# Residual rows through DRAM, first tiles in their place, and adj*x half a chunk later in a four-layer graph network on one Trainium2 core

## The chip, the core and the metric

The kernel runs on one core of a Trainium2 chip. The metric is the device time of one execution in microseconds (us). The engines are TensorE (PE, matrix products), VectorE (DVE), ScalarE (ACT), GpSimd (POOL) and SyncE (SP, which issues all DMAs here). Each has its own instruction stream and they meet only at semaphores: `wait_ge(s, n)` stops an engine's stream until the semaphore has reached n, `then_inc` raises it when an instruction is done.

## The reference

Four layers are applied to x (4096 rows of 128), each followed by a residual sum and a layer norm over the 128 columns:

```
x = _layernorm(x + _L0_gnn_ref(x, adj, ...))    # dinv*(adj+I)*dinv @ standardized(x @ W.T + b)
x = _layernorm(x + _L1_gnn_ref(x, adj, ...))    # softmax over neighbours of x@H_v, times x
x = _layernorm(x + _L2_gnn_ref(x, adj, ...))    # weights(adj) @ (x @ W + B)
x = _layernorm(x + _L3_gnn_ref(x, adj, ...))

# _L3_gnn_ref
h = relu(adj @ x @ gcn_w + gcn_b); h = layernorm(h) * ln_g + ln_b
xz = h @ w_in;  xc, z = xz[:, :256], xz[:, 256:]
u = silu(conv4(xc) + conv_b);  dbc = u @ w_xp          # dt (8), B (16), C (16)
dt = softplus(dbc[:, :8] @ w_dt + b_dt);  dA = exp(dt * A);  dBu = dt * B * u
state = dA * state + dBu;  ys = state @ C              # over 4096 rows, 256 channels, 16 states
return ((ys + u * D_skip) * silu(z)) @ w_out
```

adj is 4096 x 4096, of zeros and ones, about 0.8% of them ones.

## The kernel before, in words

**Front (`front()`, 0 to 557 us).** adj is read once from DRAM in 128 pieces of 512 KB, turned into 0/1, transposed by PE and kept as fp8 in the 128 KB per partition tile `big` (view `at8`). Float32 operands of the products are split into three bf16 parts (tiles `z1`, `z2`), so that three fast products give one exact one. Layer 0 is computed in eight groups of 512 rows (`entry`, accumulators `acc(k)`). For each group k, ACT copies the sum out (`turned_out(k)`, L605), PE turns it back (`back(k)`, L484), DVE adds it to the rows and takes their statistics (`rows_in`), POOL forms the reciprocal spread, ACT norms the rows (`norm(k)`, L569) and DVE takes their layer 1 score (`score(k)`, L761). After four groups have scores, their spread is reduced over the partitions on POOL (L401), which gives the shift of the softmax; ACT then computes the first weights (`weight(0)`, L612), DVE splits them (`weight_columns(0)`, `weighted(0)`, `rest_of(0)`) and ACT rounds the parts (`parts(0)`, L619). In ACT's program `weight(0)` stands ahead of `turned_out(6)`, and in DVE's `weight_columns(0)` and `weighted(0)` ahead of `score(5)`. PE then runs the layer 1 products (`neighbours`, L524, 1024 matmuls), which start once the first parts of z2 are there. Layer 2's weights are all zero for this adj; what is left of it, a second norm, is folded into the statistics of layer 1. The first 84 of the 96 matmuls of adj*x for layer 3's first 512 rows follow.

**Last layer (`fast_mamba()`, 557 us to the end).** The 4096 rows are cut into NC = 8 chunks of 512 and each chunk into S = 16 turns, one for each state; turn t is state n = t % 16 of chunk c = t // 16. In a turn:

- ACT computes two decays exp(dt*A) (`act_main`, L1776) and later keeps the last column of each scan as the next chunk's start (`act_keep`, L1758).
- POOL multiplies dt*u by B (`pool_main`, L1818), for half of the states (`POOL_C`) also the state by C two turns later (L1826).
- DVE runs the two scans (`dve_scan`, L1865) and for the other states the product with C (L1872).
- PE adds the products up over the states (`pe_sum`, L1664): a DVE product one turn later, a POOL product three turns later.
- SP fetches the rows of B and C, spread over the partitions, from the DRAM tensor `bc_rows`, three buffers each.

Work pairs (`w_pairs`) carry dt*u*B and the products; a pair is used again when PE has summed it. There are four pairs in chunk 0 and six afterwards.

The preparation of chunk k stands in the turns of chunk k-1 by three tables (`PE_STEPS`, `ACT_STEPS`, `DVE_STEPS`: step, turn counted from the start of chunk k-1, negative ones in chunk k-2). Its steps are: adj*x (96 matmuls, `pe_ax`, L907), copied out by ACT (`ax`, L1685); `h` (PE: bias L1611 and gcn_w L1614; ACT: relu L1690); `stats` (DVE L1831) and POOL's norm (L1789 to L1794); `hn` (ACT L1694); `hT` (PE L1620, ACT L1700); `z0`, `z1`, `x0`, `x1`, `dbc`, `dt0`, `dt1` (PE, each through the one bank PB, each copied out by ACT before the next); then the softplus as `exp`, `p`, `ln` on ACT (L1734, L1740, L1747) and `a`, `bc` on DVE (L1846, L1852, L1854), and dt*u on POOL (L1802). The chunk before last is gated (`dve_gate`, L1879, L1882), projected (`pe_out`, L1675), added to the residual and normed (`dve_out`, L1888; `act_out`, L1782) and stored. For chunk 0 the same steps stand in front of the turns with pieces of adj*x between them.

**Where tiles lie.** `region(k)` is the part of `big` that holds adj's rows of chunk k; it is free when adj*x of chunk k is done. Chunk k's tiles (u, dt, z, dt*u, stage) lie in `region(k + 1)`, so that ACT's first copy of chunk k waits until adj*x of chunk k+1 is done:

```
def own(k):
    v = region(k + 1 if k + 1 < NC else 2)
...
if i == 0 and k + 1 < NC:
    act.wait_ge(m["ax_ps"], k + 2)
```

The residual x stays in `xs` to the end. In the loop adj*x of chunk c+3 is computed in turns 9 to 15 of chunk c, 12 matmuls each, the last 12 in turn 0 of the next chunk, and copied out by ACT in turn 1. In front of the loop adj*x of chunks 1 and 2 is computed whole.

## Time and profile before

| | |
|---|---|
| time, median of 3 runs | 1180.6 us (1180.17 to 1182.0) |
| profiled execution | 1187.2 us, its span 1185.2 us |
| PE busy | 1032.6 us (87%) |
| DVE busy | 822.2 us (69%) |
| ACT busy | 589.9 us (50%) |
| POOL busy | 555.1 us (47%), nearly all of it after 619 us |
| granted TensorE clock, mean | 0.929 |
| DMA | 141.18 MB, mean 119 GB/s |

The span runs from the first to the last instruction; 2.0 us of the profiled execution lie around it. An engine that is busy half of the span can still set the time of a stage: POOL has next to nothing to do in the front and hardly a pause in the last layer. In the timeline rows below, the columns are start us, busy us, engine, line, operation, destination<-source, count; in brackets the idle time before it and what ended it. A float32 matmul stands there as two records (x2), bf16 and fp8 ones as one.

### The profile page before, as it was taken

What the parts mean: (1) busy time and instruction counts of PE and PEld (TensorE: products, weight loads), DVE (VectorE), ACT (ScalarE), POOL (GpSimd) and SP (SyncE); (2) the same over time, 40 slices, a digit from 0 to 9 for tenths busy, and PEclk for the clock granted to TensorE, in tenths of its full rate; (3) what the DMA queues carried; (4) which work ended last, traced back from release to release, by engine and by line L of the source; (5) the groups of instructions that cost most, each with busy time, mean ns of one, the idle gap of its engine ahead of it and who ended that gap; (6) DMA issues with size and microseconds to landing.
All of it is one profiled execution on the core that took longest, in us unless ns stands there. A gap on an engine that the chain in (4) does not pass through costs nothing.

```text
span 1185.2 us, 14517 instructions
## 1 busy us (share of the span) xinstructions
PE 1032.6 (87%) x4822; PEld 521.9 (44%) x4822; DVE 822.2 (69%) x1402; ACT 589.9 (50%) x1206; POOL 555.1 (47%) x551
## 2 busy tenths in 40 slices
PE   4786789999979999999987889999999999687573
PEld 3454455554435555554433343434444343333231
DVE  4768889991176654442017678988978888898984
ACT  3557777880034111111155647666575766666541
POOL 0000000000031000000008889989898998999992
PEclk9676789999989999999997999999999999888887
DMA  8748888970000000000012333433433443444441
GB/s 277 236 143 281 286 287 287 320 243 1 1 1 10 1 1 1 1 1 19 1 47 97 120 114 124 145 116 127 121 139 116 139 135 111 131 142 149 134 128 34
DMA packets 64384, 141.18 MB, mean 119 GB/s; under 512 B 8745, under 2 KB 13617, under 8 KB 64305
## 3 DMA queue, kind: packets, MB, share of 16 engines
q1 hardware_dynamic: 64304, 140.22, 36.0%
q8 instruction: 39, 0.64, 0.2%
q14 instruction: 41, 0.33, 0.1%
HBM read 137.57 MB, written 2.62 MB: 118 GB/s over the span
## 4 chain that ended last, share of the span: by engine, by line
PE 25%; POOL 14%; issue 9%; DVE 2%; ACT 1%; POOLq 0%; ACTq 0%; DVEq 0%
PE bank L1664 10%; PE bank L907 9%; POOL z L1818 6%; POOL z L1826 3%; POOL big L1818 2%; PE bank L1634 2%; POOL big L1826 1%; PE bank L1649 1%; DVE bank L1865 1%; POOL big L1802 1%; PE bank L1640 1%; PE bank L1675 1%; DVE z L1872 1%; POOL mst L1792 1%; PE bank L1614 1%
## 5 line engine op out<-in xcount | busy, mean ns | idle before, releaser
L1818 POOL TENSOR_TENSOR z<-big 128x512 f32<-128x512 f32 x184 | 230.4, 1294 | 11.4 <-PE bank L1664 11.0
L1664 PE MATMUL bank<-z,ident 128*128 128x512 f32 x368 | 189.4, 648 | 40.2 <-DVE z L1872 34.4
L1776 ACT ACTIVATE bank<-big,alog 128x512 f32<-128x512 f32 x256 | 166.5, 685 | 40.1 <-DVE big L1854 24.1
L907 PE MATMUL bank<-big,z 128*128 128x512 fp8e4 x768 | 174.7, 381 | 1.0 <-PEq L312 1.0
L524 PE MATMUL bank<-z,big 128*128 128x388 bf16 x1024 | 169.5, 327 | 0.0
L475 PE MATMUL bank<-big,z 128*128 128x512 fp8e4 x672 | 163.8, 390 | 0.1
L579 ACT ACTIVATE z<-z 128x1024 f32<-128x1024 uint32 x128 | 134.7, 1054 | 41.1 <-DVE q_mem L660 40.9
L1865 DVE TENSOR_TENSOR_SCAN bank<-bank,state,z 128x512 f32<-128x512 f32 x94 | 116.8, 1282 | 42.7 <-POOL z L1818 17.7
L731 DVE CAST big<-bank 128x1024 fp8e4<-128x1024 bf16 x96 | 117.0, 1220 | 32.3 <-PE bank L499 31.0
L1664 PEld LDWEIGHTS bank<-z,ident 128*128 128x128 f32 x368 | 72.8, 204 | 135.1 <-issue 60.2
L524 PEld LDWEIGHTS bank<-z,big 128*128 128x128 fp8e4 x1024 | 99.1, 97 | 69.9
L499 PE MATMUL bank<-ident_bf,q_mem 128*128 128x128 bf16 x1024 | 92.3, 244 | 39.5 <-DVE q_mem L660 39.1
L907 PEld LDWEIGHTS bank<-big,z 128*128 128x128 bf16 x768 | 74.4, 98 | 100.5 <-issue 21.3
L1865 DVE TENSOR_TENSOR_SCAN z<-bank,state,z 128x512 f32<-128x512 f32 x90 | 110.6, 1269 | 11.4 <-issue 5.2
L1826 POOL TENSOR_TENSOR z<-z,big 128x512 f32<-128x512 f32 x90 | 113.6, 1298 | 9.2 <-ACT state L1758 9.1
L389 POOL TENSOR_TENSOR dinv<-deg,neg_half 128x4 f32<-128x4 f32 x8 | 10.8, 1344 | 217.1 <-DVE deg L696 217.1
L499 PEld LDWEIGHTS bank<-ident_bf,q_mem 128*128 128x128 bf16 x1024 | 75.4, 110 | 74.0 <-DVE q_mem L660 57.4
L475 PEld LDWEIGHTS bank<-big,z 128*128 128x128 bf16 x672 | 64.6, 100 | 65.8 <-issue 6.1
L1818 POOL TENSOR_TENSOR big<-big 128x512 f32<-128x512 f32 x72 | 90.6, 1298 | 0.2
L660 DVE TENSOR_SCALAR q_mem<-z 128x1024 bf16<-128x1024 f32 x128 | 85.4, 683 | 3.4 <-PE bank L499 2.5
L1664 PE MATMUL bank<-big,ident 128*128 128x512 f32 x144 | 73.9, 641 | 15.8 <-DVE big L1872 15.8
L409 POOL TENSOR_TENSOR st_b<-miss,neg_half 128x4 f32<-128x4 f32 x8 | 8.1, 1015 | 141.0 <-DVE miss L886 141.0
(210 smaller groups left out, 1280.5 us busy)
## 6 DMA issues: line engine op xcount, KB each, us to landing
z<-in_adj_dram SPq DMA_DIRECT2D x128, 512.0 KB, 4.8
big<-bc_rows SPq DMA_DIRECT2D x256, 256.0 KB, 3.4
out_dram<-q_mem SPq DMA_DIRECT2D x8, 256.0 KB, 2.5
z<-in_L_gnn_conv_w_dram SPq DMA_DIRECT2D x1, 512.0 KB, 3.7
bc_rows<-big SPq DMA_DIRECT2D x8, 64.0 KB, 3.0
win<-in_L_gnn_w_in_dram SPq DMA_DIRECT2D x1, 256.0 KB, 2.6
wout<-in_L_gnn_w_out_dram SPq DMA_DIRECT2D x1, 128.0 KB
...
```

The lines of the kernel that those rows point to most:

```text
L475: last = nc.tensor.matmul(acc(k)[:, :], z, at8[:, 4 * k:4 * k + 4, jb, :], start=(jb == 0 and part == 0), stop=(jb == T - 1 and part == 2))
L499: last = nc.tensor.transpose(bank[p % 2][:, :].bitcast(BF16)[:, b * P:(b + 1) * P], q01[:, p % 2, b * P:(b + 1) * P], ident_bf[:, :])
L524: last = nc.tensor.matmul(row_bank(r)[:, 0:ZW], at8[:, r, jb, :], z2[:, jb, 0:ZW], start=(jb == 0), stop=(jb == T - 1))
L579: nc.scalar.activation(a, a.bitcast(U32), ACT.Copy, scale=2.0 ** -23, accum_out=miss[:, p:p + 1]).then_inc(bits_sum, 1)
L660: nc.vector.tensor_scalar(q01[:, p % 2, :], a, 1.0, None, ALU.is_equal).then_inc(q_rdy, 1)
L731: nc.vector.tensor_copy(big[:, p * PW:(p + 1) * PW], bank[p % 2][:, :].bitcast(BF16), saturate=False)\
L907: last = nc.tensor.matmul(l3_bank(k)[:, :], z1[:, jb, part * D:(part + 1) * D], at8[:, 4 * k:4 * k + 4, jb, :], start=(i == 0), stop=(i == ...
L1664: nc.tensor.matmul(Y[h][:, :], ident[:, :], w_pairs[pair(t)][h], start=first_of_chunk(t), stop=last_of_chunk(t)).then_inc(m["summed"], 1)
L1776: nc.scalar.activation(decay(t, h)[:, :], own(c)["dt"][h], ACT.Exp, scale=Aneg[:, h, n:n + 1])\
L1818: nc.gpsimd.tensor_tensor(w_pairs[pair(t)][h], own(c)["dtu"][h], bs[t % BUFS], ALU.mult)\
L1826: nc.gpsimd.tensor_tensor(w, w, cs_[s % BUFS], ALU.mult).then_inc(m["prod_p"], 1)
L1865: nc.vector.tensor_tensor_scan(w if is_pool(t) else dA, dA, w, state[:, h, n:n + 1], ALU.mult, ALU.add)\
```

## The change

1. **Front.** ACT copies group 6 out (`turned_out(6)`) and norms group 5 ahead of `weight(0)`; DVE takes `score(5)` ahead of `weight_columns(0)`.
2. **Tiles in their place.** Chunk k's tiles lie in `region(k)`, chunk 0's in `xs`. x is stored to a new DRAM tensor `x_rows` (2 MB) at the start of the layer, ACT's first copy of chunk 0 waits for this store, the waits on `ax_ps` are gone, and the residual is fetched back in pieces of 256 KB (`x_load`), one for each chunk, in turn 4 of the next chunk and for the last chunk in the last turn.
3. **adj*x later.** In front of the loop all of chunk 1's and the first 48 matmuls of chunk 2's are left. In the loop adj*x of chunk c+2 is finished in turns 9 to 12 of chunk c, then that of c+3 is begun in turns 14, 15 and 0, 16 matmuls each. ACT copies it out in turn 13 (before: turn 1 of the next chunk), `h` moves a turn later on each engine (`PE_STEPS`, `ACT_STEPS`, `DVE_STEPS`).
4. **Bias.** gcn_b is split into three bf16 parts (`bias3`, 96 partitions, six small DVE instructions at the start of the layer) and added by one bf16 matmul with `sel`, where before one float32 matmul did it. Its memory is in `w0T`, which layer 0 no longer needs.

```diff
-                    for k in range(6):
+                    for k in range(7):
                         turned_out(k)
                         if k >= 1:
                             norm(k - 1)
                     weight(0)
-                    turned_out(6)
-                    norm(5)
                     parts(0)
...
                     rows_in(6)
+                    score(5)
                     weight_columns(0)
                     weighted(0)
-                    score(5)
...
-            w_pairs = z2_pairs + [region(1)[2:4], region(1)[6:8]]
+            first = [xs2[:, i * CH:(i + 1) * CH] for i in range(8)]
+            w_pairs = z2_pairs + [first[2:4], first[6:8]]
+            residual = first[4:6]
             def own(k):
-                v = region(k + 1 if k + 1 < NC else 2)
+                v = region(k) if k else first
...
-                    nc.tensor.matmul(PB[:, :], ones_f[0:1, :], gbbc[0:1, :].unsqueeze(1).broadcast_to([1, 4, P]),
-                                     start=True, stop=False)
+                    if k == 0:
+                        pe.wait_ge(m["bias_rdy"], 1)
+                    nc.tensor.matmul(PB[:, :], sel[:, 0:1].broadcast_to([96, P]),
+                                     bias3[:, :].unsqueeze(1).broadcast_to([96, 4, P]), start=True, stop=False)
...
-                    if i == 0 and k + 1 < NC:
-                        act.wait_ge(m["ax_ps"], k + 2)
-                    if i == 0 and k + 1 == NC:
-                        act.wait_ge(m["o_ps"], 2)
+                    if i == 0 and k == 0:
+                        act.wait_ge(m["x_out"], 16)
                     nc.scalar.copy(o["zs"][i], PB[:, :]).then_inc(m["xz_sb"], 1)
...
                 dve.wait_ge(m["o_ps"], c + 1)
+                dve.wait_ge(m["x_back"], 16 * (c + 1))
                 if c:
                     dve.wait_ge(m["o_out"], 16 * c)
-                nc.vector.tensor_tensor(osb, PB[:, :], xs2[:, c * CH:(c + 1) * CH], ALU.add).then_inc(m["o_read"], 1)
+                nc.vector.tensor_tensor(osb, PB[:, :], residual[c % 2], ALU.add).then_inc(m["o_read"], 1)
...
                     sp.dma_start(cw_all, conv_w.partition_broadcast(P)).then_inc(m["cw_in"], 16)
+                    sp.dma_start(x_dram, xs2).then_inc(m["x_out"], 16)
...
+                    def x_load(c):
+                        if c == 0:
+                            sp.wait_ge(m["x_out"], 16)
+                            sp.wait_ge(m["yz_rdy"], NH)
+                        if c >= 2:
+                            sp.wait_ge(m["o_read"], c - 1)
+                        sp.dma_start(residual[c % 2], x_dram[:, c * CH:(c + 1) * CH]).then_inc(m["x_back"], 16)
...
-                        if n >= AX_FROM and c + 3 < NC:
-                            pe_ax(pe, c + 3, AX_N * (n - AX_FROM), AX_N * (n - AX_FROM + 1))
-                        if n == 0 and 1 <= c < NC - 2:
-                            pe_ax(pe, c + 2, AX_N * (S - AX_FROM), 3 * T)
+                        for step, ahead, lo, hi in AX_PARTS:
+                            if n == step and c + ahead < NC and (c + ahead > 2 or lo >= 48):
+                                pe_ax(pe, c + ahead, lo, hi)
...
-                        if n == 1 and 1 <= c < NC - 2:
+                        if n == 13 and c < NC - 2:
                             act_prep(act, c + 2, "ax")
...
+        AX_PARTS = [(14, 3, 0, 16), (15, 3, 16, 32), (0, 2, 32, 48), (9, 2, 48, 60), (10, 2, 60, 72), (11, 2, 72, 84),
+                    (12, 2, 84, 96)]
```

**PE, start of the last layer.** Before, from the first instruction of the layer to `dbc` of chunk 0 (L907 adj*x, L1611 and L1614 `h`, L1620 `hT`, L1628 `z0`/`z1`, L1634 `x0`/`x1`, L1640 `dbc`):

```order
L907 MATMUL bank<-big,z 128x512 x36
L1611 MATMUL bank<-gbbc,ones_f 128x512
L1614 MATMUL bank<-gw,big 128x128 x4
L907 MATMUL bank<-big,z 128x512 x48
L1620 MATMUL bank<-ident,z 128x128 x4
L907 MATMUL bank<-big,z 128x512 x24
L1628 MATMUL bank<-q_mem,win 128x512
L907 MATMUL bank<-big,z 128x512 x12
L1628 MATMUL bank<-q_mem,win 128x512
L907 MATMUL bank<-big,z 128x512 x12
L1634 MATMUL bank<-q_mem,z 128x512 x4
L907 MATMUL bank<-big,z 128x512 x12
```

The same stretch after (the lines are now L906, L1615, L1618, L1624, L1632, L1638):

```order
L906 MATMUL bank<-big,z 128x512 x24
L1615 MATMUL bank<-w0T,sel 128x512
L1618 MATMUL bank<-gw,big 128x128 x4
L906 MATMUL bank<-big,z 128x512 x42
L1624 MATMUL bank<-ident,z 128x128 x4
L906 MATMUL bank<-big,z 128x512 x12
L1632 MATMUL bank<-q_mem,win 128x512
L906 MATMUL bank<-big,z 128x512 x10
L1632 MATMUL bank<-q_mem,win 128x512
L906 MATMUL bank<-big,z 128x512 x10
L1638 MATMUL bank<-q_mem,z 128x512 x4
L906 MATMUL bank<-big,z 128x512 x10
```

Ahead of `h` stand 24 matmuls of adj*x instead of 36, ahead of `hT` 66 instead of 84, ahead of `z0` 78 instead of 108.

**PE in the loop, turn 11 to turn 0 of a chunk with adj*x.** Before (L1675 `out`, L1664 sums):

```order
L1675 MATMUL bank<-wout,big 128x128 x8
L907 MATMUL bank<-big,z 128x512 x24
L1664 MATMUL bank<-z,ident 128x512 x2
L1664 MATMUL bank<-big,ident 128x512 x2
L1611 MATMUL bank<-gbbc,ones_f 128x512
L1614 MATMUL bank<-gw,big 128x128 x4
L907 MATMUL bank<-big,z 128x512 x12
L1664 MATMUL bank<-big,ident 128x512 x2
L907 MATMUL bank<-big,z 128x512 x12
L1664 MATMUL bank<-z,ident 128x512 x2
L907 MATMUL bank<-big,z 128x512 x12
L1664 MATMUL bank<-z,ident 128x512 x4
```

After (the lines are now L1679 and L1668):

```order
L1679 MATMUL bank<-wout,xs 128x128 x8
L906 MATMUL bank<-big,z 128x512 x24
L1668 MATMUL bank<-z,ident 128x512 x2
L1668 MATMUL bank<-xs,ident 128x512 x4
L1615 MATMUL bank<-w0T,sel 128x512
L1618 MATMUL bank<-gw,big 128x128 x4
L906 MATMUL bank<-big,z 128x512 x16
L1668 MATMUL bank<-z,ident 128x512 x2
L906 MATMUL bank<-big,z 128x512 x16
L1668 MATMUL bank<-z,ident 128x512 x4
```

`h` now stands behind the sums of turns 13 and 14, and three blocks of 12 have become two of 16 there.

**ACT in the loop, turn 13 to turn 1.** Before (L1776 decays, L1758 kept columns, L1747 `ln`, L1690 `h`, L1782 `out`, L1694 `hn`, L1685 `ax`, L1700 `hT`):

```order
L1747 ACT_TABLE_LOAD
L1747 ACTIVATE bank<-z 128x512
L1747 ACTIVATE bank<-q_mem 128x512
...
L1690 ACTIVATE z<-bank 128x512
...
L1782 ACTIVATE q_mem<-q_mem,onb,mst 128x128 x4
...
L1694 ACTIVATE z<-z,hnb,mst 128x128 x4
...
L1685 COPY big<-bank 128x512
L1700 ACTIVATE q_mem<-bank,lnb,lng 128x512
```

After (the lines are now L1689 `ax`, L1749 `ln`, L1784 `out`, L1694 `h`, L1698 `hn`, L1704 `hT`):

```order
L1689 COPY big<-bank 128x512
L1749 ACT_TABLE_LOAD
L1749 ACTIVATE bank<-z 128x512
L1749 ACTIVATE bank<-q_mem 128x512
...
L1784 ACTIVATE q_mem<-q_mem,onb,mst 128x128 x4
L1694 ACTIVATE z<-bank 128x512
...
L1698 ACTIVATE z<-z,hnb,mst 128x128 x4
...
L1704 ACTIVATE q_mem<-bank,lnb,lng 128x512
```

The copy of adj*x left its place ahead of `hT` and stands ahead of `ln`; the relu of `h` went behind `out`.

## Rows read from the trace of the kernel before

**Rows 1.** Stages (chunks 3, 6): span, busy (count) of PE, PEld, DVE, ACT, POOL; clock.

```profile
831.30:899.80 68.50, 65.91 (x219) 29.65 (x218) 58.98 (x76) 44.02 (x98) 64.50 (x59) 1.00 0.39 128
1035.20:1100.00 64.80, 50.60 (x113) 21.35 (x114) 59.04 (x72) 43.41 (x99) 64.41 (x60) 0.88 0.40 135
```

**Rows 2.** Whom POOL waited for, 619 us on: total, times, longest.

```profile
POOL z L1818 <- PE bank L1664: 11.0, 4, 3.5
POOL z L1826 <- ACT state L1758: 9.1, 3, 3.6
POOL big L1826 <- ACT state L1758: 7.2, 2, 3.6
```

**Rows 3.** Timeline of POOL: two waits of chunk 0, one of chunk 4.

```profile
674.09 2.49 POOL L1818 TENSOR_TENSOR z<-big 128x512 f32<-128x512 f32 x2 [3.54 <-PE bank L1664]
689.24 2.49 POOL L1818 TENSOR_TENSOR z<-big 128x512 f32<-128x512 f32 x2 [2.83 <-PE bank L1664]
...
915.87 2.50 POOL L1826 TENSOR_TENSOR z<-z,big 128x512 f32<-128x512 f32 x2 [3.59 <-ACT state L1758]
```

**Rows 4.** Timeline of PE in the front.

```profile
347.37 1.12 PE L484 MATMUL bank<-ident,z 128*128 128x128 f32 x4 [5.86 <-ACT z L605]
348.28 4.04 PE L475 MATMUL bank<-big,z 128*128 128x512 fp8e4 x12
...
368.37 4.12 PE L524 MATMUL bank<-z,big 128*128 128x388 bf16 x24
```

**Rows 5.** Timeline of ACT in the front.

```profile
346.54 0.31 ACT L612 ACTIVATE st_a<-srow,shift 128x16 f32<-128x16 f32 x1 [4.77 <-DVE shift L829]
346.75 0.57 ACT L605 COPY z<-bank 128x512 f32<-128x512 f32 x1
...
355.32 1.65 ACT L569 ACTIVATE xs<-xs,miss,st_b 128x128 f32<-128x128 f32 x4 [8.00 <-POOL miss L398]
```

**Rows 6.** Timeline of PE, start of the last layer and its first idle time.

```profile
557.50 7.94 PE L907 MATMUL bank<-big,z 128*128 128x512 fp8e4 x36 [1.03 <-PEq L312]
565.36 1.12 PE L1611 MATMUL bank<-gbbc,ones_f 1*128 1x512 f32 x2
566.41 1.16 PE L1614 MATMUL bank<-gw,big 128*128 128x128 f32 x8
567.41 10.52 PE L907 MATMUL bank<-big,z 128*128 128x512 fp8e4 x48
...
602.33 1.88 PE L1640 MATMUL bank<-big,wxp 128*104 128x512 f32 x4
...
628.39 1.11 PE L1620 MATMUL bank<-ident,z 128*128 128x128 f32 x4 [9.36 <-ACT z L1694]
```

**Rows 7.** Timeline of ACT: norm of chunk 0's h.

```profile
572.29 1.65 ACT L1694 ACTIVATE z<-z,hnb,mst 128x128 f32<-128x128 f32 x4 [4.08 <-POOL hnb L1794]
```

**Rows 8.** DMA issues of the page: KB each, median us to landing.

```profile
z<-in_adj_dram SPq DMA_DIRECT2D x128, 512.0 KB, 4.8
```

**Rows 9.** Timeline of PE in chunk 3: adj*x, sums of turn 13, hT.

```profile
884.55 5.34 PE L907 MATMUL bank<-big,z 128*128 128x512 fp8e4 x24
889.73 3.60 PE L1664 MATMUL bank<-z,ident 128*128 128x512 f32 x8
...
909.94 0.60 PE L1620 MATMUL bank<-ident,z 128*128 128x128 f32 x4
```

**Rows 10.** Timeline of ACT in chunk 3: ln, then the copy of adj*x.

```profile
886.62 1.28 ACT L1747 ACT_TABLE_LOAD   x1
...
913.16 0.59 ACT L1685 COPY big<-bank 128x512 f32<-128x512 f32 x1 [5.24 <-PE bank L907]
```

**Rows 11.** Timeline of DVE in chunk 3: bc, gate, scan of turn 1.

```profile
891.39 0.67 DVE L1852 TENSOR_TENSOR bank<-bank,big 128x512 f32<-128x512 f32 x1
...
909.28 0.76 DVE L1879 SCALAR_TENSOR_TENSOR bank<-big,dsk,bank 128x512 f32<-128x512 f32 x1 [1.63 <-PE bank L1664]
...
912.07 2.45 DVE L1865 TENSOR_TENSOR_SCAN z<-bank,state,z 128x512 f32<-128x512 f32 x2
```

More of the change, by code:

```diff
@@ L122, in build @@
         shift = sb("shift", [P, 1])
-        wr = sb("wr", [P, T])
+        wr = w0T[:, D // 2:D // 2 + T]
+        bias3 = w0T[0:96, 0:D // 2].bitcast(BF16)
         bcol = sb("bcol", [P, 1])
@@ L1238, in build @@
                  "prod_v prod_p summed yz_rdy o_ps o_read ovar orstd o_rdy o_out osb_free A_rdy "
-                 "cw_in wk_rdy stage_rdy bc_out sp_p sp_a zs_rdy hpow opow lnc_rdy").split()
+                 "x_out x_back cw_in wk_rdy stage_rdy bc_out sp_p sp_a zs_rdy bias_rdy hpow opow lnc_rdy").split()
         m = {n: sem("m_" + n) for n in names}
@@ L1522, in _ @@
                         seq.leave(NC)
+        x_dram = nc.dram_tensor("x_rows", [P, N], F32).ap()
         bc_dram = nc.dram_tensor("bc_rows", [NC, 2 * S, CH], F32).ap()
@@ L1938, in _ @@
                             store(c - 2)
+                        if n == 4 and c:
+                            x_load(c - 1)
+                        if t == TN - 1:
+                            x_load(c)
                     for c in (NC - 2, NC - 1):
@@ L1945, in _ @@
                     pe_ax(pe, 0, 3 * L3_EARLY, 3 * T)
-                    pe_ax(pe, 1, 0, 24)
+                    pe_ax(pe, 1, 0, 12)
                     pe_prep(pe, 0, "h")
-                    pe_ax(pe, 1, 24, 72)
+                    pe_ax(pe, 1, 12, 54)
                     pe_prep(pe, 0, "hT")
-                    pe_ax(pe, 1, 72, 96)
+                    pe_ax(pe, 1, 54, 66)
                     pe.wait_ge(m["wk_rdy"], K)
@@ L1953, in _ @@
                         pe_prep(pe, 0, step)
-                        pe_ax(pe, 2, 12 * i, 12 * (i + 1))
-                    pe_ax(pe, 2, 84, 96)
+                        if i < 3:
+                            pe_ax(pe, 1, 66 + 10 * i, 76 + 10 * i)
+                        else:
+                            pe_ax(pe, 2, 12 * (i - 3), 12 * (i - 2))
                     for k, step in [s for t in range(-4, 0) for s in steps(PE_STEPS, t)]:
@@ L1981, in _ @@
                         act_prep(act, 0, step)
+                    for step in ("z0", "z1", "x0"):
+                        act_prep(act, 0, step)
                     act_prep(act, 1, "ax")
-                    for step in ("z0", "z1", "x0", "silu", "stage", "dt0", "dt1", "exp", "p", "ln"):
+                    for step in ("silu", "stage", "dt0", "dt1", "exp", "p", "ln"):
                         act_prep(act, 0, step)
-                    act_prep(act, 2, "ax")
                     for k, step in [s for t in range(-4, 0) for s in steps(ACT_STEPS, t)]:
@@ L2024, in _ @@
                     nc.vector.memset(h_all[:, 0:K - 1], 0.0).then_inc(m["carried"], 1)
+                    left = osb[0:96, 0:P]
+                    seq(nc.vector.tensor_copy(bias3[:, :], gbbc[0:96, :]))
+                    seq(nc.vector.tensor_tensor(left, gbbc[0:96, :], bias3[:, :], ALU.subtract))
+                    seq(nc.vector.tensor_copy(bias3[32:64, :], left[32:64, :]))
+                    seq(nc.vector.tensor_copy(bias3[64:96, :], left[64:96, :]))
+                    seq(nc.vector.tensor_tensor(left[64:96, :], left[64:96, :], bias3[64:96, :], ALU.subtract))
+                    nc.vector.tensor_copy(bias3[64:96, :], left[64:96, :]).then_inc(m["bias_rdy"], 1)
                     dve.wait_ge(m["cw_in"], 16)
@@ L2048, in build @@
         SP_P, SP_LN = 12, 13
-        AX_FROM, AX_N = 9, 12
-        PE_STEPS = [("h", -3), ("hT", 0), ("z0", 1), ("z1", 2), ("x0", 3), ("x1", 5), ("dbc", 8), ("dt0", 9), ("dt1", 10)]
-        ACT_STEPS = [("h", -2), ("hn", 0), ("hT", 1), ("z0", 2), ("z1", 3), ("x0", 5), ("silu", 7), ("stage", 9),
+        AX_PARTS = [(14, 3, 0, 16), (15, 3, 16, 32), (0, 2, 32, 48), (9, 2, 48, 60), (10, 2, 60, 72), (11, 2, 72, 84),
+                    (12, 2, 84, 96)]
+        PE_STEPS = [("h", -2), ("hT", 0), ("z0", 1), ("z1", 2), ("x0", 3), ("x1", 5), ("dbc", 8), ("dt0", 9), ("dt1", 10)]
+        ACT_STEPS = [("h", -1), ("hn", 0), ("hT", 1), ("z0", 2), ("z1", 3), ("x0", 5), ("silu", 7), ("stage", 9),
                      ("dt0", 10), ("dt1", 11), ("exp", 11), ("p", SP_P), ("ln", SP_LN)]
-        DVE_STEPS = [("stats", -2), ("a", SP_P), ("bc", SP_LN)]
+        DVE_STEPS = [("stats", -1), ("a", SP_P), ("bc", SP_LN)]
         def enter_branch():
```

## The prediction

> **What bounds the kernel now.** I read the page for the engines' shares, then the windows by stage, then whom POOL waits for, and last the timelines around each wait. The reader is to see this. In the last layer POOL is the pacemaker: in chunk 6, which has no adj*x, it is busy 64.4 of 64.8 us [rows 1]. In chunk 3 it is busy the same 64.5, but the chunk takes 68.5 us, and PE is then busy 65.9 [rows 1]. From 619 us on POOL's work is a fixed string, so the layer gains only where this string starts sooner or waits less. Its waits before the last norm are 27.3 us: 11.0 for PE's sums in chunk 0, and 16.3 (9.1 + 7.2, five times) for a kept column, once at each passage from chunks 0 to 4 into the next (1.9, then four times 3.6) [rows 2, 3]. The layer's start is PE's: it runs without a gap from 557.50 to 602.33, and the steps of chunk 0 stand between blocks of adj*x [rows 6]. In the front PE has one gap that matters: 5.86 us ahead of L484, ended by ACT's copy L605 [rows 4]; behind it PE is busy without a break to the branch at 556 us, so what the gap gives up reaches the end.
>
> **Front: 5.3 us.** L605 of group 6 stood behind `weight(0)`, which waited for the shift until 346.54 [rows 5]. Moved ahead, it follows the norm of group 4, which ends at 341.8 (4.77 ahead of 346.54 [rows 5]). PE stopped at 347.37 - 5.86 = 341.51 and gets the copy at 341.8 + 0.6 (346.75 to 347.37, copy and signal) = 342.4: a gap of 0.9. Behind the old gap PE ran at the low clock: four turns took 0.91 (347.37 to 348.28) and 12 matmuls about 3.45, against 0.44 and 2.6 elsewhere, so 1.3 more [rows 4, 6]. PE would reach layer 1 at 368.37 - 5.0 - 1.3 = 362.1 less a little. What is late next is ACT: `weight(0)` now stands behind the norm of group 5, which POOL's reduction holds until 355.32, so it ends at 357.3 [rows 5]. From there the chain to the first parts of z2 is 1.0 (split), 1.3 (weighted), 0.6, 0.7, 0.6 and 0.7 with short waits, so 361.9: just in time. `turned_out(7)` behind `parts(2)` then costs PE about 0.6 to 1. The sum is 5.3; bounds 3 (the parts come late by 2) and 6.3 (whole gap and cold stretch).
>
> The Trainium skill (TensorE: Matmul & The Clock Gate, Part 1) says that the slow clock is the default state and activity releases it; the trace agrees, with 1.12 for the four turns behind the gap against 0.60 for the same four at 909.94 [rows 4, 9].
>
> **Start of the last layer: 8.5 us.** One matmul of adj*x takes 0.216 us (10.4 / 48, 567.41 to its successor) [rows 6]. Ahead of `h` 12 fewer: 2.6. The bias is one bf16 matmul instead of a float32 one: 1.05 (565.36 to 566.41) becomes about 0.25, 0.8 less. Ahead of `hT` 6 fewer: 1.3; ahead of `z0` 12 fewer: 2.6; between `z0` and `x1` three blocks of 10 for 12: 1.3. That is 8.5 before rounding, and `dbc` starts at 593.8 instead of 602.33 [rows 6]. PE stays the last to be waited for if the others keep up: the norm of h was ready at 573.9 [rows 7], now 3.4 earlier at 570.5, and PE comes to `hT` at 573.1; ACT's copy of adj*x of chunk 1 falls between `x0` and the silu and is over 1 us ahead of `x1`'s end. From `dbc` to dt the steps and the blocks of 12 are the same, so POOL's string starts 8.5 earlier.
>
> Two covers. The six bias instructions on DVE (0.2 each, 1.4 with their links) run while it waits for conv_w, done at 559 with `h` at 562.7. The store of x is new: 2 MB issued at 558, needed by ACT's copy of `z0` at 577.2, so it has 19 us. Four pieces of 512 KB one after the other at 4.8 each would be 19.2 [rows 8]; at the rate at which the same DMA engines read adj (287 GB/s on the page) it is 7.3 and some latency. I take 9, hidden: a cost of 0, at worst 7 if it landed only when `z0` was copied before. The Trainium skill (DMA: Bandwidth & Descriptors, Anatomy of one DMA) gives 2.0 us and the bytes at 436 GB/s, by which the store would take 6.8 us; nothing in the sum hangs on it.
>
> The 48 matmuls that leave the start come into the loop. PE's idle time ahead of `hT` of chunk 1 grows from 9.36 to about 13 [rows 6]. It already runs slowly behind it (1.11 for four turns), so I count nothing.
>
> **Chunk 0: 3.9 us.** Three of the four waits for PE stay (the longest is the 3.54 at 674.09 [rows 3]): the sums stand behind `x1`, `dbc` and the block of turn 10 as before. The wait of 2.83 at 689.24 [rows 3] goes: it was the sum behind `h` and a block of 12 in turn 13, both gone from there. The 1.9 at the passage (16.3 - 4 x 3.6) goes, as ACT no longer waits for adj*x in turn 1. A pair reused one sum earlier costs back about 0.9.
>
> **Passages 1 to 4 into the next chunk: 1.5 us each, 6.0.** Before, in chunk 3: POOL runs out at 912.28 and gets the kept column of turn 1 at 915.87 [rows 3]. ACT was held for 5.24 by the copy of adj*x until 913.16 [rows 10]; this wait is gone. DVE, though, ended the scan of that turn at 914.5 only [rows 11], so with ACT free and DVE as before 2.4 of the 3.6 would remain. Now DVE. The copy of adj*x stands in turn 13 ahead of `ln`, and its last matmuls end at 889.73 [rows 9]: ACT reaches it at 886.62 [rows 10] and waits 3.2, so `ln` is 3.8 late. DVE was busy until 891.39 [rows 11] and needs the first `ln` at 892.35, so only 1.0 gets through. Then PE: from the sums at 889.73 to `hT` it needed 20.2 [rows 9]; now two sums and one (5.2), `h` 1.25, 16 matmuls 3.45, sum 1.7, 16 again 3.45, two sums 3.4: 18.5. DVE's statistics (2.0) move from turn 14 to 15 with their input just there (relu ends at 902.0, scan at 902.0), and its last product ends at 905.2, 1.1 later than before. The gate's wait of 1.63 for PE [rows 11] is gone, the gate starts at 908.8, the scan of turn 1 ends at 914.05, ACT keeps it at 914.3. POOL's own norm of h waits 0.9 for the statistics meanwhile. So POOL goes on at 914.35 instead of 915.87. Bounds: 3.6 (all gone) and 0 (statistics or `ln` later by another 1.5).
>
> **Passage from chunk 5: 2.1 us lost.** It had no wait, because no adj*x stood in chunk 5's turns 9 to 15. Now 48 matmuls stand in its turns 9 to 12 and ACT's copy in turn 13, so it behaves as the others: 914.35 - 912.28. Bounds 0 and 3.6.
>
> **Nothing elsewhere.** The eight fetches of x (256 KB against 256 of the same size for B and C) are issued behind the fetches of turn 4 and needed in turn 12. The chunks 6 and 7 are unchanged.
>
> **Sum.** 5.3 + 8.5 + 3.9 + 6.0 - 2.1 = 21.6. Against the profiled execution, 1187.2 becomes 1165.6; that execution stood 6.6 above the median of the runs, so the timed run goes from 1180.6 to **1159.0 us**.
>
> **Rivals.**
>
> A. *The loop gives more.* If ACT's early copy and DVE's order cost nothing, all waits but the three early ones of chunk 0 (11.0 - 2.8 = 8.2) go: 27.3 - 8.2 = 19.1 in place of 7.8, so 32.9 in all and 1147.7. Against it speaks that DVE itself is nearly without idle time from turn 12 to the gate. 8 in 100.
>
> B. *The loop gives nothing.* PE's busy time in a chunk with adj*x is still about 65 of the 65 that POOL needs [rows 1], so each hiccup counts. Passages 1 to 4 stay, that of chunk 5 costs 3.6: 5.3 + 8.5 + 3.9 - 3.6 = 14.1 and 1166.5. 17 in 100.
>
> C. *The store of x holds the start.* It lands at 584 or later, as if its rows went out at a quarter of the rate of adj's: `z0` is then no earlier than before and 7 of the 8.5 are lost: 1166.0. Against it: nothing else uses the DMA engines then. 5 in 100.
>
> D. *Slower: the copy ahead of `ln` goes through whole.* The place is ACT in turn 13 of chunks 0 to 5. If DVE's work did not cover it, each dt would be 3.8 late and POOL with it: 3.8 in each of six passages, the gain of 6.0 gone, and 3.6 more in chunk 5: 3.9 - 22.8 - 3.6 = -22.5 against 13.8 of front and start, so 8.7 slower, 1189.3. It decides from the point where DVE is through with the scan of turn 13 before ACT has its copy; the rows have it 1.7 us behind that copy's matmuls (891.39 against 889.73). 4 in 100.
>
> The forecast has the other 66.
>
> **Numbers.** This kernel's runs tell a change of 0.2% (2.4 us) from none. Forecast, A, B and C are all faster: 0.93 after leaving 0.03 for mishaps that eat nearly all; slower 0.04. The forecast's own range is 1153 to 1165; the range that holds 8 in 10 takes in C and most of B and half the way to A: 1150 to 1168.
>
> **What would show it.** In the changed profile: PE's gap ahead of back(6) near 1 us and the layer 1 products starting near 363; `dbc` of chunk 0 about 36 us behind the layer's start instead of 45; POOL's wait of 2.8 in turn 15 of chunk 0 gone; at each passage a POOL wait of about 2, also at that of chunk 5; an ACT wait of about 3 in turn 13; DVE without a wait ahead of the gate; 16 matmuls of adj*x in a row at the high clock. Wrong would be: ACT's first copy of z0 released by a DMA; POOL waits above 3.6; or layer 1 starting behind 365.

## The result, and the profile after

| | before | after |
|---|---|---|
| time, median | 1180.4 us (1176.1 to 1182.0), 4 runs | 1151.3 us (1148.3 to 1152.8), 4 runs |
| ratio, 95% interval | 1 | 0.9753 (0.9729 to 0.9778) |
| profiled execution; its span | 1187.2; 1185.2 us | 1151.3; 1149.6 us |
| PE, DVE, ACT, POOL busy | 1032.6, 822.2, 589.9, 555.1 us | 1011.1, 823.0, 590.8, 555.0 us |
| granted TensorE clock, mean | 0.929 | 0.940 |

The change takes 29.1 us off the median; the interval of the ratio is 26 to 32 us. Forecast were 21.6, and 1159.0 us.

I read the after trace against the rows of before, stretch by stretch, and cut each trace at the same five places: the start of the long block of 144 matmuls behind the reading of adj, the first matmul of layer 1, the first matmul of the last layer, POOL's first dt*u, and the last norm.

| stretch | forecast | traces |
|---|---|---|
| reading adj, to the long block (279.96 before, 275.18 after) | 0 | -4.8 |
| front, from there to the last layer | -5.3 | -5.8 |
| start of the last layer, to POOL's first dt*u | -8.5 | -8.8 |
| waits of POOL in chunk 0 | -3.9 | -6.0 |
| passages 1 to 4 | -6.0 | -9.9 |
| passage from chunk 5 | +2.1 | +1.4 |
| last norm | 0 | -2.0 |
| sum | -21.6 | -35.9 (spans: -35.6) |

The first line does not belong to the change, as e8 shows; whether the last does stays open (below). Without the two the traces give -29.1, as the medians do. That the two agree to a tenth is luck: 1.35 of the line of chunk 0 is a wait that differs as much between two runs of one kernel (below).

The timeline of PE in the front after (columns as in [rows 4]):

```profile
337.52 0.66 PE L485 MATMUL bank<-ident,z 128*128 128x128 f32 x4 [0.77 <-ACT z L606]
...
357.33 4.12 PE L525 MATMUL bank<-z,big 128*128 128x388 bf16 x24 [0.36 <-DVE z L818]
361.69 0.55 PE L485 MATMUL bank<-ident,z 128*128 128x128 f32 x3 [0.23 <-ACT z L606]
```

The gap of 5.86 [rows 4] is 0.77, and the four turns (PE's transposes) behind it run at the high clock (0.66 instead of 1.12). From the long block to layer 1 it was 88.41 us and is 82.15 (357.33 - 275.18), 6.3 less; the new wait of 0.36 for DVE's parts is in this. From there to the last layer it takes 0.5 longer than before, and 0.23 of this is the new wait for `turned_out(7)`.

PE at the start of the last layer, after:

```profile
546.92 5.35 PE L906 MATMUL bank<-big,z 128*128 128x512 fp8e4 x24 [1.03 <-PEq L313]
552.10 0.38 PE L1615 MATMUL bank<-w0T,sel 96*128 96x512 bf16 x1
552.32 1.05 PE L1618 MATMUL bank<-gw,big 128*128 128x128 f32 x8
...
562.28 0.60 PE L1624 MATMUL bank<-ident,z 128*128 128x128 f32 x4
...
582.96 1.88 PE L1644 MATMUL bank<-xs,wxp 128*104 128x512 f32 x4
```

`dbc` starts 36.04 us behind the layer's first matmul, before 44.83 [rows 6]. PE has no idle time up to it, so nothing became late. The new DMAs on the page (KB each, us to landing):

```profile
x_rows<-xs SPq DMA_DIRECT2D x1, 2048.0 KB, 9.0
xs<-x_rows SPq DMA_DIRECT2D x8, 256.0 KB, 3.8
```

The store of x lands in 9.0 us, ten before ACT's first copy of `z0`, which PE releases as before; it costs nothing. The Trainium skill (DMA: Bandwidth & Descriptors, Anatomy of one DMA) fits 2.0 us and the bytes at 436 GB/s to DMAs that GpSimd issues; an estimate by that fit is 6.8 us. This store is issued by SyncE, and the trace is longer by 2.2.

POOL's waits in the last layer after, chunk 0's four and one of chunk 3 (the timelines of all passages read alike):

```profile
621.72 2.50 POOL L1820 TENSOR_TENSOR z<-xs,big 128x512 f32<-128x512 f32 x2 [2.17 <-PE bank L1668]
642.41 2.50 POOL L1820 TENSOR_TENSOR z<-xs,big 128x512 f32<-128x512 f32 x2 [1.05 <-PE bank L1668]
653.34 2.49 POOL L1820 TENSOR_TENSOR z<-xs,big 128x512 f32<-128x512 f32 x2 [3.52 <-PE bank L1668]
677.50 7.41 POOL L1820 TENSOR_TENSOR z<-big 128x512 f32<-128x512 f32 x6 [0.22 <-PE bank L1668]
...
866.35 2.50 POOL L1828 TENSOR_TENSOR z<-z,big 128x512 f32<-128x512 f32 x2 [1.11 <-ACT state L1760]
...
998.64 2.49 POOL L1828 TENSOR_TENSOR xs<-xs,big 128x512 f32<-128x512 f32 x2 [1.42 <-ACT state L1760]
```

The rows at 866.35 and its like are not the old wait made shorter. The old one stood in turn 3 of the new chunk (its product takes up the scan of turn 1) and is gone. The new one stands in turn 15 of the old chunk. What it waits for is seen on ACT and DVE of the same stretch:

```profile
859.47 0.59 ACT L1689 COPY big<-bank 128x512 f32<-128x512 f32 x1 [3.34 <-PE bank L906]
860.07 1.28 ACT L1749 ACT_TABLE_LOAD   x1
861.37 0.60 ACT L1749 ACTIVATE bank<-z 128x512 f32<-128x512 f32 x1
...
864.79 1.30 ACT L1778 ACTIVATE bank<-big,alog 128x512 f32<-128x512 f32 x2 [1.00 <-DVE big L1856]
866.03 0.27 ACT L1760 COPY state<-z 128x1 f32<-128x1 f32 x2
```

```profile
862.00 0.70 DVE L1854 TENSOR_TENSOR bank<-bank,big 128x512 f32<-128x512 f32 x1 [0.98 <-ACT bank L1749]
862.73 0.69 DVE L1856 TENSOR_TENSOR big<-bank,big 128x512 f32<-128x512 f32 x1
...
878.22 0.75 DVE L1881 SCALAR_TENSOR_TENSOR bank<-big,dsk,bank 128x512 f32<-128x512 f32 x1
```

ACT waits 3.34 for adj*x ahead of `ln`; DVE gets `ln` 0.98 late; ACT's next decays wait for DVE, and in ACT's queue the kept column that POOL needs stands behind them. The gate at 878.22 has no wait. Two chunks with adj*x by the windows (columns as in [rows 1]):

```profile
734.35:800.34 65.99, 65.05 (x218) 29.50 (x217) 58.90 (x76) 44.12 (x99) 64.49 (x58) 1.00 0.44 137
800.34:866.35 66.01, 65.07 (x218) 29.49 (x217) 58.91 (x76) 44.13 (x99) 64.50 (x58) 1.00 0.42 137
```

A chunk takes 66.0 us where it took 68.5, with the same 64.5 of POOL. PE is busy 65.07 of 66.01 and yet does not bound it: in e5 below the same work fits into 65.1.

### The profile page after: what moved, and what is told of

The parts are those of the page before. It is cut to its first block, busy times and chain, and to the rows that moved or that the text cites. A ratio compares the mean times of both kernels' runs of the same rounds, so it can differ in the third digit from the quotient of the medians.

```text
span 1149.6 us, 14512 instructions
## 1 busy us (share of the span) xinstructions
PE 1011.1 (88%) x4814; PEld 513.8 (45%) x4814; DVE 823.0 (72%) x1408; ACT 590.8 (51%) x1206; POOL 555.0 (48%) x551
## 4 chain that ended last, share of the span: by engine, by line
PE 27%; POOL 11%; issue 8%; DVE 4%; ACT 1%; DVEq 0%; POOLq 0%; ACTq 0%
PE bank L1668 12%; PE bank L906 8%; POOL z L1820 6%; PE bank L1638 3%; POOL z L1828 2%; POOL xs L1820 1%; DVE bank L1867 1%; PE bank L1653 1%; PE bank L1679 1%; PE bank L1644 1%; POOL xs L1828 1%; DVE z L1867 1%; POOL big L1804 1%; DVE z L1874 0%; POOL mst L1794 0%
## 5 line engine op out<-in xcount | busy, mean ns | idle before, releaser
L1668 PE MATMUL bank<-z,ident 128*128 128x512 f32 x368 | 185.6, 638 | 32.6 <-DVE z L1874 25.7
L1820 POOL TENSOR_TENSOR z<-big 128x512 f32<-128x512 f32 x152 | 189.6, 1282 | 0.6 <-PE bank L1668 0.2
L906 PE MATMUL bank<-big,z 128*128 128x512 fp8e4 x768 | 173.3, 379 | 1.0 <-PEq L313 1.0
L476 PE MATMUL bank<-big,z 128*128 128x512 fp8e4 x672 | 161.5, 386 | 0.2 <-DVE big L730 0.2
L1778 ACT ACTIVATE bank<-big,alog 128x512 f32<-128x512 f32 x224 | 145.6, 685 | 19.6 <-DVE z L1848 10.7
L1668 PEld LDWEIGHTS bank<-z,ident 128*128 128x128 f32 x368 | 71.8, 202 | 127.1 <-issue 59.1
L906 PEld LDWEIGHTS bank<-big,z 128*128 128x128 bf16 x768 | 73.8, 98 | 98.8 <-issue 18.5
L1820 POOL TENSOR_TENSOR xs<-big 128x512 f32<-128x512 f32 x72 | 90.1, 1284 | 0.2
L1668 PE MATMUL bank<-xs,ident 128*128 128x512 f32 x144 | 73.3, 636 | 11.0 <-DVE xs L1874 10.7
```

The lines of the kernel that those rows point to most:

```text
L476: last = nc.tensor.matmul(acc(k)[:, :], z, at8[:, 4 * k:4 * k + 4, jb, :], start=(jb == 0 and part == 0), stop=(jb == T - 1 and part == 2))
L906: last = nc.tensor.matmul(l3_bank(k)[:, :], z1[:, jb, part * D:(part + 1) * D], at8[:, 4 * k:4 * k + 4, jb, :], start=(i == 0), stop=(i == ...
L1668: nc.tensor.matmul(Y[h][:, :], ident[:, :], w_pairs[pair(t)][h], start=first_of_chunk(t), stop=last_of_chunk(t)).then_inc(m["summed"], 1)
L1778: nc.scalar.activation(decay(t, h)[:, :], own(c)["dt"][h], ACT.Exp, scale=Aneg[:, h, n:n + 1])\
L1820: nc.gpsimd.tensor_tensor(w_pairs[pair(t)][h], own(c)["dtu"][h], bs[t % BUFS], ALU.mult)\
```

## The experiments

Each ratio is to the kernel before, run beside it. Since reading adj varies from run to run (e8), single traces are compared by what is left of the span from the long block on: 905.2 us before, 874.4 after.

**e1: the front's edit alone** (the kernel before, with `for k in range(7)` and `score(5)` ahead of `weight_columns(0)`).

> The kernel before with part 1 of the change alone (group 6 copied out and group 5 normed ahead of weight(0), score(5) ahead of the weight columns). Theory: PE's gap of 5.86 us ahead of back(6) shrinks to about 0.8 and its slow stretch of 1.3 us goes, minus 0.6 us of new waits, so 5.8 us less, nothing else changes: ratio 0.995. Rival (the front's gain is eaten, as weight(0) now comes 10 us later): PE waits for the first parts of z2, under 2 us gained.

Measured 1169.95 us, ratio 0.9942 (0.9903 to 0.9981). From the long block to layer 1 it took 81.63, and the gap is 0.78:

```profile
333.05 0.66 PE L484 MATMUL bank<-ident,z 128*128 128x128 f32 x4 [0.78 <-ACT z L605]
352.35 4.12 PE L524 MATMUL bank<-z,big 128*128 128x388 bf16 x24
```

The front's share is thus shown by itself: 6.3 us in the trace, from the long block to the last layer. The timed ratio (2.2 to 11.5 us) agrees, but tells little more.

From the long block to the end, though, e1 is 9.3 us shorter than before (896.0), and its last layer has no edit. Most of the other 3 us are two waits of POOL: 0.37 instead of 1.95 at the passage of chunk 0, and 11.44 instead of 12.42 ahead of the last norm. The first two rows are of before, the other two of e1:

```profile
702.63 1.12 PE L1620 MATMUL bank<-ident,z 128*128 128x128 f32 x4 [2.35 <-ACT z L1694]
710.19 2.50 POOL L1826 TENSOR_TENSOR z<-z,big 128x512 f32<-128x512 f32 x2 [1.95 <-ACT state L1758]
```

```profile
686.76 0.66 PE L1618 MATMUL bank<-ident,z 128*128 128x128 f32 x4 [2.34 <-ACT z L1692]
692.75 2.50 POOL L1824 TENSOR_TENSOR z<-z,big 128x512 f32<-128x512 f32 x2 [0.37 <-ACT state L1756]
```

Behind the same idle time of PE the four turns take 1.12 in one trace and 0.66 in the other, and the 12 matmuls of adj*x behind them 3.91 and 2.75; ACT, which waits for these, comes 1.6 sooner. So 1.6 of the 1.95 at this passage was PE's low clock, and a single trace can gain or lose it without any edit there.

**e2: the bias alone** (the kernel before, with the bf16 matmul).

> The kernel before with part 4 alone (the bias of h by one bf16 matmul). Theory: 0.8 us less PE time ahead of chunk 0's h, and 0.8 us less in each passage, where ACT waits for adj*x behind PE's queue: POOL's wait at the passage 3.6 -> 2.8, in all 4 to 5 us, ratio 0.996. Rival (float32 or bf16, PE's queue is not what is waited for): 0.8 us, which can't be told from none.

Measured 1169.91 us, ratio 0.9921 (0.9894 to 0.9947), that is 6 to 12 us: more than the theory's 4 to 5. Where it goes is seen at POOL:

```profile
640.43 2.49 POOL L1821 TENSOR_TENSOR z<-big 128x512 f32<-128x512 f32 x2 [2.28 <-PE bank L1667]
...
686.19 2.49 POOL L1821 TENSOR_TENSOR z<-big 128x512 f32<-128x512 f32 x2 [1.80 <-PE bank L1667]
705.55 2.49 POOL L1829 TENSOR_TENSOR z<-z,big 128x512 f32<-128x512 f32 x2 [0.38 <-ACT state L1761]
```

The string starts 1.03 earlier, the wait of 2.83 is 1.80, and the passages of 3.6 are 2.6 each, since before the bias matmul stood on the chain that POOL waited for there. That is 6.1 us. The trace from the long block on is 9.1 shorter (896.1). The rest is mostly two waits that this edit is not shown to move: the first one of chunk 0, 2.28 instead of 3.52 (two runs of one kernel differ as much, e5 and e12), and the passage of chunk 0, 0.38 instead of 1.95, where PE's turns take 0.66 as in e1, which has the old bias. In the prediction the bias was counted once, in the start (0.8). In the loop of after it is hidden, as e6 shows.

**e3: the tiles' place alone** (the kernel before, with the store and the fetches of x, `own(k) = region(k)`, and no wait on `ax_ps`).

> The kernel before with part 2 alone (tiles in region(k), chunk 0's in xs, x through DRAM and back, no waits on ax_ps), order of all engines otherwise as before. Theory: the tiles' place moves nothing by itself, as PE's order is the same and adj*x is done when ACT copies z0: within 0.5 us; the store of 2 MB lands 9 us after its issue and holds nothing. Rival: the store or the eight fetches crowd the fetches of B and C, DVE or POOL waits for a DMA: over 3 us slower.

Measured 1180.73 us, ratio 0.9998 (0.9977 to 1.0019), and the passage of chunk 0 as it was:

```profile
710.42 2.49 POOL L1828 TENSOR_TENSOR z<-z,big 128x512 f32<-128x512 f32 x2 [1.98 <-ACT state L1760]
```

2 MB more of stores and 2 MB more of fetches cost nothing, and the place alone gains nothing. It is what permits the later adj*x.

**e4: ACT's copy of adj*x one turn later** (the kernel before, `if n == 1` becomes `if n == 2`). It tells what the passages waited for: head 0's kept column, which ACT could deliver as soon as DVE's first scan of the turn is done, or, as the prediction had it, the end of both scans.

> The kernel before, only ACT's copy of adj*x of chunk c+2 moved from turn 1 to turn 2 (behind the decays and the kept columns of that turn). Theory H0 (POOL's product needs the kept column of head 0 only, and ACT was held by the copy): POOL's wait at a passage goes from 3.6 to about 1.2, and to 0 at the first one, 8 to 11 us in all. Theory H1 (my forecast's: the column of head 1 decides): 3.6 -> 2.4, 6 to 7 us. Rival (PE's time in a chunk, 66.0 us, becomes the bound): the chunks stay at 68 us or more, under 3 us gained.

Measured 1170.04 us, ratio 0.9922 (0.9895 to 0.9948). The same passage as the 3.59 of [rows 3]:

```profile
901.07 2.49 POOL L1826 TENSOR_TENSOR z<-z,big 128x512 f32<-128x512 f32 x2 [1.45 <-ACT state L1758]
```

3.59 became 1.45 and the first passage's 1.95 nothing, though PE's turns there take 1.11 as before: with the copy out of the way PE's low clock no longer reaches POOL. With both scans awaited 2.4 would have stayed. So POOL's product of head 0 starts on head 0's column, as the kernel has it: the wait for `kept` stands inside POOL's loop over the two heads. This one number in ACT's program was worth about 9 us to the kernel before.

**e5 and e12: `ln` first** (after, in ACT's turn 13 the copy of adj*x behind the preparation's `ln` instead of ahead of it). It takes away the wait that I hold responsible for turn 15.

> The changed kernel, only ACT's copy of adj*x in turn 13 moved behind the two ln of that turn. Theory (the 1.1 us that POOL still waits once a chunk, in turn 15, is the ln that stands behind the copy's wait for PE: the kept column of turn 13 stands behind the decay of turn 14, which waits for dt): these waits go, 4 x 1.1 + 1.4 = 5.9 us less. Rival (PE, busy 65.05 of a chunk's 66.0 us, with a fixed wait of 0.7, is the bound behind it): the wait moves to another place and under 1.5 us is gained.

> The kernel with ln first once more on this chip, so that the three above are compared with it side by side: 1145.7 within 3 us; and its waits in chunk 0 near 2.2 to 3.4, 1.1 and 3.5 us, in turn 15 near 0.23 us.

Measured 1145.67 us, ratio 0.9732 (0.9699 to 0.9765), and again 1145.88 us, ratio 0.9714 (0.9684 to 0.9745). POOL in turn 15 and ACT ahead of it, in e5:

```profile
857.65 2.50 POOL L1828 TENSOR_TENSOR z<-z,big 128x512 f32<-128x512 f32 x2 [0.23 <-ACT state L1760]
```

```profile
849.85 0.60 ACT L1749 ACTIVATE bank<-z 128x512 f32<-128x512 f32 x1
...
851.88 0.58 ACT L1689 COPY big<-bank 128x512 f32<-128x512 f32 x1 [0.91 <-PE bank L906]
```

The four waits of 1.1 are 0.24 or less and the 1.42 from chunk 5 is 0.33; a chunk takes 65.1 us. The chain of turn 15 is shown by this: `ln` late, decays late, kept column late. The medians are 5.6 and 5.4 us below that of after, near the theory's 5.9, though the kernels were not run side by side. From the long block on the span is 870.8 and 871.1 instead of 874.4, only 3.6 and 3.3 less, as the last norm's wait is 11.46 and 12.39 in these two traces instead of 10.41, and in e5 the first wait of chunk 0 is 3.43 instead of 2.17.

**e6: float32 bias in the new order** (after, with the old bias matmul).

> The changed kernel with the bias of h again by one float32 matmul (the three bf16 parts are still formed). Theory (PE is not the bound of a chunk any more, the ln is): 0.8 us more at the start of the layer, little in the loop, 1 us in all, not to be told from none. Rival (PE's queue is the bound): PE's 65.05 us of a chunk become 65.9, the chunks grow by up to 0.8 us each, 4 to 5 us in all.

Measured 1153.1 us, ratio 0.9777 (0.9751 to 0.9802). POOL's string starts 1.02 later, which is the start's 0.8 and a little, and the waits of turn 15 grow by 0.17 or less:

```profile
677.54 7.40 POOL L1820 TENSOR_TENSOR z<-big 128x512 f32<-128x512 f32 x6 [0.72 <-PE bank L1668]
734.36 2.50 POOL L1828 TENSOR_TENSOR z<-z,big 128x512 f32<-128x512 f32 x2 [1.14 <-ACT state L1760]
```

By the timed runs this can't be told from after (the intervals overlap); by the trace the bias is worth 2 to 3 us: the span from the long block on is 878.0 instead of 874.4, but 1.3 of it is the first wait of chunk 0 (3.49 instead of 2.17), which differs from run to run. What the bias gave alone at the passages (e2) and what the new order gave there are the same microseconds and do not add up.

**e7: old blocks of adj*x in front** (after, with 24, 48 and 24 matmuls of chunk 1 ahead of `z0` and 48 of chunk 2 up to `x1`; behind `dbc` no block is left).

> The changed kernel, adj*x of chunk 1 again whole ahead of z0 (36, 48 and 24 matmuls ahead of h, hT and z0), then the 48 of chunk 2 in four blocks of 12; ACT copies it out ahead of z0 again. Theory (PE's queue sets the start): dbc of chunk 0 begins 7.7 us later behind the layer's start; up to 2 us come back as no block stands between dbc, dt0 and dt1: 6 to 8 us slower than the changed kernel. Rival (the start is set by ACT's and DVE's steps or by the store of x): under 2 us.

Measured 1157.14 us, ratio 0.9849 (0.9808 to 0.9890), 5.9 above after; from the long block on the trace is 6.7 longer (881.1). `dbc` starts 43.81 behind the layer's start (588.37 - 544.56) instead of 36.04:

```profile
544.56 7.94 PE L906 MATMUL bank<-big,z 128*128 128x512 fp8e4 x36 [1.03 <-PEq L313]
...
588.37 1.88 PE L1644 MATMUL bank<-xs,wxp 128*104 128x512 f32 x4
```

POOL's first is 5.6 later; that it isn't 7.8 is because nothing stands between `dbc` and dt here. The start's gain is the order of PE's blocks.

**e8: the kernel before once more**, one execution.

> The kernel before, unchanged, for a second trace. Theory: the changed kernel's profile began layer 0's last groups 4.8 us sooner than that of before, which no edit explains, and ended 2.0 us sooner in the last sums, at the high clock; both are differences from run to run, so this trace shows another length of the adj stage (up to some us) and either clock at the end. Rival: it shows the same times at both places as the first trace, and the change made them.

Measured 1179.05 us. Its long block starts at 271.9, not 279.96, and from there on the span is 905.2 us, the same as in the first trace to 0.1. Over all fourteen traces this start lay between 268.6 and 280.3, in no order with the kernels (e2 and e3 280.2 and 280.3, e5 268.6). So the 4.8 us of the table's first line are a difference of runs. The other half of the expectation did not come true: at the end this trace is as slow as the first (12.30 and 12.42 us ahead of the last norm).

**e9, e10, e11: what chunk 0 waits for.** Chunk 0's waits are still 2.2 + 1.1 + 3.5 us, in turns 5, 9 and 11. e9 gives the last 48 matmuls of chunk 2's adj*x to PE's idle time of 13 us ahead of `hT` of chunk 1:

```diff
+                    pe_ax(pe, 2, 48, 96)
...
-                            if n == step and c + ahead < NC and (c + ahead > 2 or lo >= 48):
+                            if n == step and 2 < c + ahead < NC:
```

e10 gives chunk 0 two more pairs of work buffers, for turns 4 and 5; e11 does both. All three start from `ln` first.

```diff
-            w_pairs = z2_pairs + [first[2:4], first[6:8]]
+            w_pairs = z2_pairs + [first[2:4], first[6:8], region(1)[2:4], region(1)[6:8]]
```

> The kernel after with ln first (the chunk of statistics copied behind the logarithm), and the last 48 matmuls of chunk 2's adj*x issued in PE's idle time of 13 us between h and hT of chunk 1, instead of in turns 9 to 12 of chunk 0. 48 matmuls of 0.216 us are 10.4 us and fit into that idle time; hT then starts as before. Theory (chunk 0 is set by what PE does in it, and PE comes out of a long idle time at the low clock): PE keeps the high clock over the gap, the first wait of chunk 0 (2.2 to 3.5) shrinks, and the wait of 3.5 us in turn 11 goes or shrinks, since PE has 10.4 us less ahead of the sums there: 3 to 6 us less than the kernel with ln first (1145.7), 1140 to 1143. Rival (the waits of chunk 0 come from the pairs of work buffers, that is from the order in which columns become free, not from PE's load): at most the clock's share, under 1.5 us, and the wait of turn 11 stays above 3.

> The kernel after with ln first, and two more pairs of work buffers for turns 4 and 5 of chunk 0. Rival theory (buffers): the waits of turns 5 and 9 (3.4 + 1.1 us) go, and the time falls by 4 to 4.5 us against the kernel with ln first (1145.7), to 1141 to 1142. Theory (PE's load sets chunk 0): what goes at turns 5 and 9 comes back at turn 11, where PE's sums stand behind adj*x of the next chunk: 0 to 1.5 us less.

> Both edits together on the kernel with ln first: the 48 matmuls in the idle time ahead of the loop, and the two more pairs. If both limits are real and each hides the other, this gains more than the two apart in sum: up to all of chunk 0's waits, 7 to 8 us, 1138 to 1139. If only one of them counts, it is as fast as the better of the two.

Measured on one chip, beside 1145.88 for `ln` first (e12): e9 1144.6 us, ratio 0.9709 (0.9679 to 0.9738); e10 1140.07 us, 0.9677 (0.9644 to 0.9709); e11 1138.69 us, 0.9666 (0.9633 to 0.9698). POOL's waits in chunk 0 of e9:

```profile
620.22 2.49 POOL L1820 TENSOR_TENSOR z<-xs,big 128x512 f32<-128x512 f32 x2 [2.23 <-PE bank L1668]
...
659.19 4.95 POOL L1820 TENSOR_TENSOR z<-xs,big 128x512 f32<-128x512 f32 x4 [1.07 <-PE bank L1668]
674.07 6.17 POOL L1820 TENSOR_TENSOR z<-big 128x512 f32<-128x512 f32 x5 [0.80 <-PE bank L1668]
```

Of e10, and of e11:

```profile
645.83 2.49 POOL L1822 TENSOR_TENSOR z<-xs,big 128x512 f32<-128x512 f32 x2 [2.96 <-PE bank L1670]
```

```profile
654.06 4.95 POOL L1822 TENSOR_TENSOR z<-xs,big 128x512 f32<-128x512 f32 x4 [1.21 <-PE bank L1670]
```

My theory, that PE's load sets chunk 0, holds only for the wait of turn 11: 3.54 became 1.07 and 0.80, 1.7 less in all where I had expected 3 to 6, and by the timed runs e9 is not told from e12. The buffers decide more: 2.2 and 1.1 are gone, 3.5 is 3.0, and nothing came back later, so that 6.8 of waits became 3.0. My expectation that they would come back in turn 11 was wrong. The intervals of the ratios of e10 and e12 overlap, but the times of their runs don't (1138.7 to 1143.9 against 1144.1 to 1147.8). With both the three become 1.2, but a wait of 1.28 stands at 1002, as in e6 and e7 (0.33 in e12), and the timed gain of e11 over e10 is within the noise. e11 is the fastest kernel of this study, 42 us below before on the same chip (its runs from 1138.1 to 1142.9), and 12.6 below after, which was not run beside it. From the long block on: e12 871.1, e9 867.6, e10 864.1, e11 864.0; of each of these differences to e12 2.0 is the last norm's (below).

## Why the prediction was right or wrong

**The sign and the order of size** were right, and the time is inside the range of 1150 to 1168, near its lower end. It is outside the likeliest case's own range (1153 to 1165). Rival A, at 1147.7, was nearer (3.6 off against 7.7), and I had given it 8 in 100. Its mechanism did not come true either: it let ACT's early copy cost nothing, but the copy costs 1.1 in each chunk, and the waits fell by 14.5, where I had 7.8 and A had 19.1. Nearest to A's loop is e5's kernel. The terms that follow miss by 0.5, 0.3, 2.1, 3.9 and 0.7 us, all to the same side: the time lies in the range although the loop gave nearly twice what I had for it.

**Front, 5.3: right.** The traces give 5.8, and e1 gives 6.3 by itself. The gap is 0.77 (forecast 0.9), the parts came 0.36 late instead of just in time, `turned_out(7)` cost 0.23 instead of 0.6 to 1. Layer 1 started at 357.33, but part of that is the run: behind the long block it came 6.3 earlier, as forecast (368.37 to 362.1).

**Start, 8.5: right**, 8.8 measured; e7 puts most of it back. Rival C (store of x) fell: 9.0 us of the 19 it had.

**Chunk 0, 3.9: too small by 2.1.** The waits of 2.83 and 1.9 went as forecast, though 1.6 of the 1.9 was PE's low clock, which I had not seen (e1). The shortened reuse that I priced at 0.9 cost 0.22. And the first wait fell from 3.52 to 2.17. That last one need not be the change's: the two runs of `ln` first, one kernel, show 3.43 and 2.23 there, and PE at the sums behind `hT` shows why:

```profile
603.22 3.62 PE L1668 MATMUL bank<-z,ident 128*128 128x512 f32 x4
606.64 1.67 PE L1632 MATMUL bank<-q_mem,win 128*128 128x512 f32 x2
```

```profile
607.96 3.00 PE L1668 MATMUL bank<-z,ident 128*128 128x512 f32 x4
610.79 1.02 PE L1632 MATMUL bank<-q_mem,win 128*128 128x512 f32 x2
```

The first two rows are e5's, the other two e12's. Behind the same 13 us of idle time the clock is still low 4.3 us after the start of `hT` (602.32) in e5, where two records take 1.67, and high 3.7 us after it (607.05) in e12, where they take 1.02.

**Passages 1 to 4, 1.5 each: the step that failed.** They gave 2.5 each. Two errors stood in it, of opposite sign. First, I let POOL wait for the column of the second scan (914.3), though its product begins with head 0, whose scan ends a scan (1.2) earlier; e4 shows that with DVE as before only 1.45 stays, not 2.4. In after the gate's wait of 1.63 for PE is gone too, as forecast, and POOL has no wait left at the passage. Second, I had ACT's wait ahead of `ln` (3.2, measured 3.34) and that DVE lets 1.0 of it through (0.98 measured), but followed it only along DVE's own work to the gate, not along ACT's queue: the decays wait for DVE and the kept column stands behind them. That is the 1.1 in turn 15, and e5 takes it away. Each chunk pays it once, 2.5 = 3.6 - 1.1.

**Passage from chunk 5, 2.1 lost:** 1.4, by the same chain as the others' 1.1 and not the one forecast. Rival D, the copy ahead of `ln` going through whole, needed 3.8 in each of six passages; 1.1 went through in four and 1.4 in the fifth. Its place and its kind were right, its size not.

**Last norm, not forecast.** POOL's last wait for statistics was 12.42 and is 10.41. Behind it are PE's last eight sums, 5.71 us before and 3.70 after:

```profile
1162.58 5.71 PE L1664 MATMUL bank<-z,ident 128*128 128x512 f32 x8 [1.67 <-DVE z L1872]
```

```profile
1128.74 3.70 PE L1668 MATMUL bank<-z,ident 128*128 128x512 f32 x8 [0.71 <-DVE z L1874]
```

The last chunk's work is the same in both; the granted clock over these eight is 0.64 before and 1.00 after. With `ln` first the wait was 11.46 in one run and 12.39 in the other, so a run alone can move it by 0.9; but the after kernel, e6, e7, e9, e10 and e11 all have 10.41, and before 12.42 and 12.30. The traces of before with one edit lie between and beyond (e1 11.44, e2 11.98, e3 12.45, e4 13.58), though none touches the last chunk's work. Whether the change's shift in time has a part in it stays open: no run separates it.

**The profiled execution against the median.** The profiled execution of before stood 6.6 above its median, which I took over as it was, and that of after stands on its median. The table's two lines that the forecast had at 0, the reading of adj and the last norm (4.8 + 2.0), are about this size; that they are the cause is not shown.
